# Moving VectorE's remainder of the rounded probabilities ahead of the step's piece evictions

### What is the reference?

```python
q = einsum('bpd,hde->bphe', x, W_Q) + b_Q      # k and v alike; D_HEAD = 128
scores = einsum('bqhe,bkhe->bhqk', q, k) / sqrt(D_HEAD)
scores = where(causal, scores, IGNORE)
attn = softmax(scores, axis=-1)
z = einsum('bkhe,bhqk->bqhe', v, attn)
out = einsum('bqhe,hed->bqd', z, W_O) + b_O
...
h = layernorm(x) * (1 + ca) + sa
x = x + ga * attention(h)
h = layernorm(x) * (1 + cb) + sb
x = x + gb * experts(h)
```

### Which lines change?

`half_lo` of the step's own tile is called ahead of the loop over the step's pieces and of `bound`, no longer behind them. It still follows the maxima and the reciprocal. Its operands, its waits, and the order of every other engine are as they were.

```diff
                         if first and (u, q) == (1, 0):
                             dve.wait_ge(S["h1_lo"], NORM1_BANKS - EARLY)
+                        half_lo(i, u, q)
                         for n, what, k in pieces:
                             if what in TAKE and (what != "wo" or last and u == UNITS - 1):
                                 TAKE[what](bank_of(n, k), *target(i, u, what, k), k)
                         if not last and (u, q) == NORMS_AT:
                             bound(i)
-                        half_lo(i, u, q)
                         if first and u == 0:
                             if q < 2:
                                 center1(q)
```

### Where does the old version spend its time?

The page is one execution under the profiler, slowest core; times in us unless marked ns, Lnnn a source line. Parts: engine busy times, 40 slices in busy tenths (PEclk is TensorE's granted clock), DMA queues, the critical chain, the costliest instruction groups (busy, mean ns, idle before and its releaser), DMA issues. The chain is left out here.

```text
span 1033.2 us, 20161 instructions
## 1 busy us (share of the span) xinstructions
PE 936.6 (91%) x5441; PEld 739.0 (72%) x5441; DVE 809.6 (78%) x2114; ACT 481.6 (47%) x953; POOL 658.8 (64%) x851
## 2 busy tenths in 40 slices
PE   5889898989999999999999999999999995888997
PEld 5677676767777677777777777777777674667886
DVE  7588786887788778877887788778879978677666
ACT  2465454544554455445554454445544443233432
POOL 2468675766676767676767676767676776244534
PEclk9899999999999999999999999999999997798999
DMA  5255455555544454445544554455445572420001
GB/s 174 58 89 96 89 132 89 95 91 97 127 93 90 91 129 96 89 87 128 101 84 87 128 101 85 89 128 99 87 86 102 133 134 55 77 72 1 22 21 41
DMA packets 322102, 94.80 MB, mean 92 GB/s; under 512 B 312433, under 2 KB 318705, under 8 KB 321905
## 3 DMA queue, kind: packets, MB, share of 16 engines
q1 hardware_dynamic: 322032, 94.08, 44.1%
HBM read 16.42 MB, written 2.10 MB: 18 GB/s over the span
## 5 line engine op out<-in xcount | busy, mean ns | idle before, releaser
L685 POOL TENSOR_SCALAR halves<-probs,inv_sum 128x128 f16<-128x128 f32 (+7 forms) x256 | 222.8, 870 | 256.2 <-issue 171.4
L1137 DVE SCALAR_TENSOR_TENSOR halves<-probs,inv_scaled,halves 128x128 f16<-128x128 f32 (+7 forms) x256 | 264.5, 1033 | 45.3 <-POOL inv_scaled L687 45.0
L987 ACT ACTIVATE probs<-s_tile,neg_max 128x128 f32<-128x128 f32 (+7 forms) x256 | 188.9, 738 | 200.1 <-DVE neg_max L1098 199.3
L1094 DVE TENSOR_REDUCE m_rest<-s_tile 128x1 f32<-128x128 f32 (+6 forms) x224 | 153.1, 684 | 0.0
L814 PE MATMUL s_tile<-k_hi,q_hi 128*128 128x512 f32 (+3 forms) x384 | 139.5, 363 | 13.7 <-ACT probs L987 13.2
L814 PE MATMUL z_bank<-pT,v_hi 128*128 128x512 f16 (+3 forms) x384 | 127.2, 331 | 23.1 <-DMA pT<-halves 22.0
L815 PE MATMUL s_tile<-k_lo,q_hi 128*128 128x512 f32 (+3 forms) x384 | 134.2, 349 | 0.0
L816 PE MATMUL s_tile<-k_hi,q_lo 128*128 128x512 f32 (+3 forms) x384 | 133.5, 348 | 0.0
L815 PE MATMUL z_bank<-pT,v_hi 128*128 128x512 f16 (+3 forms) x384 | 126.7, 330 | 0.0
L816 PE MATMUL z_bank<-pT,v_lo 128*128 128x512 f16 (+3 forms) x384 | 123.3, 330 | 0.0
L814 PE MATMUL p_bank<-h_hi,w_qkv_hi 128*128 128x512 f32 x256 | 104.2, 407 | 15.0 <-POOL w_qkv_lo L718 10.0
(11 more groups left out here) (228 smaller groups left out, 2264.2 us busy)
## 6 DMA issues: line engine op xcount, KB each, us to landing
pT<-halves SPq DMA_TRANSPOSE x512, 2.6
raw<-in_wqkv SPq DMA_DIRECT2D x7, 768.0 KB, 4.9
raw<-in_wo SPq DMA_DIRECT2D x8, 256.0 KB, 2.9
out<-acc SPq DMA_DIRECT2D x3, 512.0 KB, 3.0
acc<-in_x SPq DMA_DIRECT2D x2, 512.0 KB, 4.9
wm<-in_wmod SPq DMA_DIRECT2D x1, 1024.0 KB, 9.0
acc<-in_x SPq DMA_DIRECT2D x1, 1024.0 KB, 11.2
raw<-in_wa SPq DMA_DIRECT2D x1, 1024.0 KB, 5.3
```

The costliest lines, as they stand in the source:

```text
L685: pool.tensor_scalar(halves[s][:, 0, 0:q + 1, :], probs[s][:, 0:(q + 1) * P].rearrange("p (k n) -> p k n", n=P), inv_sum[:, s:s + 1], P_SC ...
L987: nc.scalar.activation(probs[s][:, 0:w], s_tiles[q % 2][:, 0:w], ACT.Exp, bias=neg_max[:, s:s + 1], scale=SCALE, accum_out=row_sum[:, s:s ...
L1094: v.tensor_reduce(out=m_rest[:, s:s + 1], in_=t[:, 0:q * P], axis=AX.X, op=ALU.max).then_inc(S["partial_max"], 1)
L1137: v.scalar_tensor_tensor(out=halves[s][:, 1, 0:q + 1, :], in0=probs[s][:, 0:(q + 1) * P].rearrange("p (k n) -> p k n", n=P), scalar=inv_sc ...
```

### What were the times without the change?

| | before |
|---|---|
| median of three runs | 1035.24 us |
| the profiled execution | 1034.97 us |
| its span | 1033.2 us |
| TensorE matmul busy | 936.6 us (91%) |
| VectorE busy | 809.6 us (78%) |
| ScalarE busy | 481.6 us (47%) |
| GpSimd busy | 658.8 us (64%) |
| mean granted TensorE clock | 0.974 |

### What did the forecast say?

The prediction took TensorE to set the pace. Late evictions cost 12 us, earlier transposes return 7 and leftover waits absorb 1.5, about +3.5 us on 1035.2: 1038 us predicted, 8 times in 10 between 1026 and 1051 us.

### Did it help?

New time over old: 0.9871, so faster.

| | before | after |
|---|---|---|
| median | 1033.5 us (4 runs) | 1020.14 us (4 runs) |
| lowest, highest | 1029.88, 1036.47 | 1019.52, 1020.30 |
| ratio, 95% interval | | 0.9871 (0.9835 to 0.9907) |
| span of the profiled execution | 1033.2 us | 1018.2 us |
| GpSimd busy | 658.8 us | 682.1 us |

A forecast was written before the change was run, and what follows sets the result against it.

The forecast's parts named there:

- TensorE sets the pace, and only waits change: Attention pairs: TensorE busy 114.21 of 120 us; the change adds and removes no work, only altering when somebody waits.
- The remainder of step 6 fills the idle time for k_hi: Step 6: the 1.14 us remainder can fill VectorE's k_hi idle time (31.7 us in 26 waits); k_lo slips about 0.4 us.
- The sum: Whole kernel: 12 - 7 - 1.5, about +3.5 us on 1035.2 us.
- The case for the other side: Filled k_hi idle cancels late evictions altogether, leaving shorter pT and exponential waits: about 1025 us; over 1% faster, chance 0.14.
- Late evictions cost 12 us: Step 7: remainder ahead of q_lo makes it 0.2 to 0.6 us late; about 0.4 us a unit, 12 us over 32.
- The other evictions have slack: Each piece eviction arrives later by the remainder ahead of it; most have slack, but not in steps 6 and 7.
- Earlier transposes in steps 2 and 3 return 7 us: Transposed blocks' second halves arrive earlier, returning about 0.65 us of each of TensorE's 11 pT waits, some 7 us.
- GpSimd would be done just in time, with no new wait on it: GpSimd's inv_scaled ends at 403.42 us, VectorE's reciprocal starts at 403.78, so no new wait on GpSimd.

### Why was the prediction wrong?

The main cause of the gain is step 6 of the 8 steps of a unit, counted from 0. There VectorE stood idle before k_lo, its part of the eviction of a k projection, until ScalarE had written its own part, k_hi (31.7 us in 26 waits between 140 and 880 us, all in this step). Behind it stood a remainder of 1.14 us that needed nothing of what VectorE waited for. Put ahead, the remainder runs in that idle time. With step 6 alone changed the kernel took 1009.11 us (ratio 0.9774); with every step changed but step 6 it took 1048.62 us (1.0173); with all of them 1020.14 us (0.9871). So the change is a gain of one step, reduced by the others.

- **TensorE sets the pace, and only waits change.** This held: TensorE's busy time between 380 and 500 us rose from 114.21 to 115.01 us. With step 6 alone changed, one pair was 3.3 us shorter, and 3.1 of them came in at matmuls for which a wait had changed.
- **The remainder of step 6 fills the idle time for k_hi.** The prediction named this, but valued it only as a discount on late evictions: it was to bring q_lo, the eviction of step 7, "0.2 to 0.6 us late" rather than 1.28. This is the step that failed. Time that VectorE gets back in step 6 passes to all that follows it in its order: q_lo, the next unit's maxima with the exponentials behind them, and the reciprocals that GpSimd needs for its own work ahead of splitting the weights into their hi and lo parts. With step 6 alone q_lo no longer held TensorE up at all (7.0 us before). In one unit of that kernel the reciprocal came 14.78 us earlier than before, and both GpSimd's split of the weights and the matmul that had waited for it 14.80 us, where the matmuls ahead of them were only 14.19 us earlier. In the changed kernel the waits of TensorE's matmuls on the split weights went (8.5 us before), and those on the exponentials went from 10.2 to 4.1 us. The sum had no term for the split weights and none for VectorE running further ahead. The case for the other side came nearest, at 1025 us, with a chance of 0.14 for over 1% faster, but its condition, that the late evictions cost nothing, did not hold: their waits rose, as the next bullets say.
- **Late evictions cost 12 us.** This was the cost put on q_lo in step 7, and it was mis-sized: the waits for it rose from 7.0 to 10.5 us, 3.5 us in all. Counted from VectorE's reciprocal of step 6, q_lo did start 0.52 us later, as forecast, but TensorE waited only 0.13 us longer for it (0.43 us against 0.30), since VectorE itself ran some 0.4 us further ahead of TensorE. With every step moved but step 6 these waits rose to 39.3 us. The move in step 7 was not run alone.
- **The other evictions have slack.** Wrong for z_lo, evicted in step 5, which TensorE reads in step 6 for the output projection. The waits for it rose from 1.2 to 18.7 us. TensorE's work behind such a wait comes later too, k's projection with it: in two of the four units of a pair VectorE still idled 1.65 and 1.7 us for k_hi in the changed kernel, and 0.4 us with step 5 left as before. That kernel, with all other steps changed, took 1013.46 us.
- **Earlier transposes in steps 2 and 3 return 7 us.** The wait for pT, the transposed probabilities, was sized rightly, 18.2 to 11.5 us with these steps changed alone, but the time was not returned: that kernel took 1040.07 us (1.0058). In unit 2 of a pair the remainder now stood 0.74 us for GpSimd's inv_scaled, with q_lo and the chain called `bound` behind it, and the waits on the exponentials rose by 6.0 us over the kernel. That unit was 0.6 us longer, some 4.6 of the 7.7 us lost; the rest is not accounted for, save that in the profiled run the granted clock was 0.50 for 6 us after one wait for pT, against 3 us before. That GpSimd would be done just in time, with no new wait on it, was read from one step and did not hold in this one. In the changed kernel the waits on pT fell to 5.4 us, further than these steps alone brought them; with steps 6 and 7 alone changed they were 5.9 us, and with step 6 alone 14.3.
- **Is it the transpose of step 6 that gains?** With step 6 alone changed and that transpose held back until k_lo was out, the kernel took 1011.6 us (0.9791), as good as without the hold. The hold ended some 1.1 us sooner than the old order would have let the transpose go; that part stays open.

One rule of the Trainium skill bears on it: by PSUM — Partial Sum Buffer, section "Engine vs sequencer instructions", the queues of ScalarE, VectorE and GpSimd are strict FIFO. The trace agrees: before, the 1.14 us remainder started at 405.94 us, behind a k_lo that had held VectorE idle for 0.66 us, although its own input was complete at 403.42.

### What carries over to other kernels?

Where an in-order engine idles ahead of an instruction and the next one is ready, swapping the two can be worth more than the next wait shows: the time goes to everything behind it. Value each place of such a move by itself, with two questions: is there idle time ahead of the later instruction, and is somebody already waiting for it? Here step 6 had the first and gained 2.3% alone; step 5 had only the second, and with all other steps changed it cost 0.6%.

### What was not expected of the hardware?

Which GpSimd instruction meets VectorE's remainder changed, and with it GpSimd's speed. The rounding of 128 columns took 0.37 us at 434.73 us before, just ahead of the remainder of 1024 columns; after, it began inside that remainder and ended 0.24 us behind it. One row of GpSimd and one of VectorE before, then the same two after:

```profile
434.73 0.37 POOL L685 TENSOR_SCALAR halves<-probs,inv_sum 128x128 f16<-128x128 f32 x1 [3.62 <-issue]
...
435.14 1.28 DVE L1137 SCALAR_TENSOR_TENSOR halves<-probs,inv_scaled,halves 128x1024 f16<-128x1024 f32 x1
```

```profile
426.80 1.27 POOL L685 TENSOR_SCALAR halves<-probs,inv_sum 128x128 f16<-128x128 f32 x1 [2.83 <-issue]
...
426.56 1.27 DVE L1137 SCALAR_TENSOR_TENSOR halves<-probs,inv_scaled,halves 128x1024 f16<-128x1024 f32 x1
```

Over the kernel this form's mean went from 372 to 1255 ns, and that of 1024 columns from 1118 to 1864 ns; GpSimd's busy time rose by 23.3 us. It did not set the pace: TensorE's waits on GpSimd's split weights went at the same time. The slowing goes both ways. VectorE's remainder of 768 columns went from 1356 to 1000 ns mean with the change, and with step 6 alone, the fastest kernel, that of 1024 columns went from 1331 to 1822 ns; in one unit there it began 0.25 us after a GpSimd addition of 1.29 us had begun, and took 2.12 us. The Trainium skill's GPSIMD Engine Reference, section "1. Specifications", says that GpSimd shares its SBUF interfaces with VectorE, with contention when a VectorE instruction has two SBUF inputs; the remainder has two, probs and halves, and these rows agree.

A wait's row can also understate it. TensorE's waits for q_lo in one pair before are put at 0.22 to 0.32 us each, but where they vanished, with step 6 alone, the same matmuls gained 0.48 to 0.58 us a unit.
